# Reordering the first expert turn, two searches, and the turns and routes between rounds of a routed layer

## The chip, the cores and the metric

The kernel runs on one core of one Trainium2 chip, in one launch. The metric is the device time in microseconds. PE is the matrix engine (TensorE), DVE the vector engine, ACT the scalar engine, POOL is GpSimd, SP issues transfers.

## The reference, cut to what matters

Four stages follow each other, each an attention over a context of 1,444 rows and a feed-forward layer, all added to `x` (16 x 100 x 128, float32). The change lies wholly in the first stage's feed-forward layer: four routed rounds over 1,600 tokens, 16 experts, one expert a token.

```python
def _unipool_layer(xt, router, W1, W2):          # xt (1600, 128), W1 (16, 128, 512), W2 (16, 512, 128)
    probs = jax.nn.softmax(xt @ router, axis=-1)
    w, idx = jnp.max(probs, axis=-1), jnp.argmax(probs, axis=-1)
    def body(acc, params):
        w1, w2, i = params
        h = jax.nn.silu(xt @ w1) @ w2
        return (acc + jnp.where(idx == i, w, 0.0)[:, None] * h, None)
    ...
xt, _ = jax.lax.scan(step, xt, routers)          # four rounds, each fed by the one before
# and for the three later attentions: k = ctx @ wk + bk, v = ctx @ wv, in the third with
# rms_norm of k over each head of 8
```

## The kernel before, in words

`l0_round` is one routed round; it is called four times, and each call is a block of its own with a barrier behind it. A round sorts the tokens by their expert. DVE counts them with a scan, POOL writes the rows to a DRAM buffer at their sorted places with 16 indirect DMAs (`sorted`), waits, and loads them back in seven groups of four blocks of 128 rows (`xs_in`). For each of the 28 blocks PE runs `up` (four matmuls into `ph`), ACT a Silu, PE `down` (four matmuls into `py`, with an expert number that PE loads from memory), DVE `keep`. DVE also copies the expert's first weights to `w1` (`weigh`). A group has to be transposed first: PE `turn(i)` into `pt`, DVE `turned_in(i)` to `xsT`. POOL writes each finished group out, and at the end fetches all rows back with 16 indirect DMAs (gathers), four for each quarter of the tokens (`fetched[g]`). DVE multiplies a quarter by its gates (`scale(g)`), PE turns it (`turn_back(g)`), ACT copies it to `k.xnT` (`keep_turned(g)`), PE multiplies it with the next router (`route(g)`), and DVE makes the choice (`pick(g)`, six small operations). The fourth round has no next router (`more` is false): its rows are added to `x` instead.

The same rounds also make, as filler, the keys and values of the context for the three later attentions (`KeyMaker`): each round does 4 of the 16 batches, two early (before the expert blocks) and two late. The values of the early pair come first, then their keys; the values of the late pair stand between the expert blocks (`values_between`), their keys behind them. The keys of a batch are 12 units on PE (`keys_pe`, x = 0 to 11): three raw projections of layer 3 into `ph` and `py`, then three norms and projections of layers 1 and 2 over the banks of `py` and `pr`. ACT squares the raw ones, keeps the projections, and makes the inverse norms (`keys_act`, in an order of its own); DVE multiplies (`normals_dve`, three chunks), and searches the largest absolute value of the kept layers 1 and 2 (`largest_dve`, two searches a batch). `keys_freed(b, x)` is PE's wait for the bank of unit x.

The order on each engine is that in which its code is written; each engine issues in order, and nothing reorders it. Between early keys and blocks it was: on PE both batches' keys, a wait for six banks, `turn(0)`, `up(0)`; on DVE `normals` and two searches of each batch, then `weigh(0)`, `turned_in(0)`, the blocks; on ACT keys, then the load of the Silu table. Behind the blocks it was: on PE keys of the first late batch, `turn_back(0)`, keys of the second, then the remaining turns and routes; on DVE `normals`, `scale(0)`, two searches, `normals`, `scale(1)`, `scale(2)`, `pick(0)`, `scale(3)`, `pick(1)` to `pick(3)`.

## Time and profile before

| | us |
|---|---|
| median of 3 runs | 2391.35 (2389.32 to 2392.45) |
| the profiled execution | 2404.29 |
| its span | 2402.5 |
| PE, ACT, DVE, POOL busy | 2112.4, 1443.8, 1321.0, 235.0 |
| mean granted TensorE clock | 0.93 of full speed |

The profiled execution is one run, taken with the profiler on; it stands 12.9 us above the median of the others. The four routed rounds begin at some 190 us of the span and end at some 826 us: they start their expert blocks at 241.4, 399.1, 559.3 and 719.1 us. A timeline row gives the start in us, the duration, engine, line, operation, tile written and tiles read, the count of instructions merged in the row, and in brackets how long the engine idled before it and what ended that. A matmul of float32 shows as two passes.

### The profile page before, as it was taken

The numbers are of one execution on the slowest core, as the hardware profiler recorded it, in microseconds if no ns is written. First come the engines' busy times: TensorE is split into PE (matmuls) and PEld (weight loads), VectorE is DVE, ScalarE is ACT, GpSimd is POOL, SyncE is SP. The second block draws the span as 40 slices with busy tenths as digits, with TensorE's granted clock in tenths as the row PEclk, the third lists the DMA queues.
The fourth block names the chain that finished last, engine by engine and source line by source line (L and its number), as shares of the span: only waits on it lengthen the run. The fifth ranks groups of instructions, "written<-read, shape, count | busy, mean of one in ns | idle before, by whom it ended". The sixth has DMA issues, their size and how long they took to land. (4 is left out here: it accounts for less than half of the span.)

```text
span 2402.5 us, 42615 instructions
## 1 busy us (share of the span) xinstructions
PE 2112.4 (88%) x16862; PEld 1384.1 (58%) x16862; DVE 1321.0 (55%) x1823; ACT 1443.8 (60%) x1784; POOL 235.0 (10%) x305
## 2 busy tenths in 40 slices
PE   5877978979889669999956999997985999997999
PEld 3554855847648346666634666664654666664554
DVE  4653343334343566777557788864456777753333
ACT  2335455445554458888835888885425888885431
POOL 1005033141330400000010000001010000000000
PEclk9988989989989879999967999998987999998999
DMA  5859346255462467777416777742026777742000
GB/s 193 261 173 342 120 145 256 105 205 187 149 249 98 153 158 182 185 185 185 109 41 161 181 184 185 185 108 64 1 43 141 183 185 185 185 117 71 0 8 7
DMA packets 119757, 352.82 MB, mean 147 GB/s; under 512 B 20160, under 2 KB 54846, under 8 KB 118942
## 3 DMA queue, kind: packets, MB, share of 16 engines
q1 hardware_dynamic: 105774, 322.41, 49.2%
q0 software_dynamic: 13776, 27.54, 3.7%
q8 instruction: 144, 2.36, 0.4%
q14 instruction: 63, 0.52, 0.1%
HBM read 257.58 MB, written 91.23 MB: 145 GB/s over the span
## 5 line engine op out<-in xcount | busy, mean ns | idle before, releaser
L960 ACT ACTIVATE a_probs<-a_score 128x1200 f32<-128x1200 f32 x768 | 857.9, 1169 | 177.0 <-PE a_score L873 177.0
L873 PE MATMUL a_score<-a_qstack,a_kstack 128*128 128x400 f32 x2304 | 552.4, 372 | 29.9 <-DVE a_kstack L1031 28.9
L873 PEld LDWEIGHTS a_score<-a_qstack,a_kstack 128*128 128x128 f32 x2304 | 379.5, 190 | 200.2 <-issue 121.6
L835 PE MATMUL a_numer<-a_probs,a_v 128*18 128x200 f32 (+1 forms) x9216 | 471.5, 335 | 0.0
L835 PEld LDWEIGHTS a_numer<-a_probs,a_v 128*18 128x18 f32 (+1 forms) x9216 | 228.6, 97 | 184.4 <-issue 88.4
L1031 DVE TENSOR_TENSOR a_kstack<-a_kraw,a_kstack 64x2888 fp32r<-64x2888 f32 x96 | 303.8, 3164 | 3.1
L1026 DVE CAST a_kstack<-a_kraw 128x2888 fp32r<-128x2888 f32 x90 | 149.8, 1665 | 14.8 <-DVE a_own L1088 8.8
L1040 DVE TENSOR_TENSOR a_qstack<-a_qrep,k_groupmask 128x1600 fp32r<-128x1600 f32 x48 | 87.6, 1826 | 119.6 <-PE a_score L873 119.1
L1684 PEld LDWEIGHTS f0r_ph<-f0r_xsT,f0r_w 128*128 128x128 f32 x896 | 118.7, 198 | 30.6 <-issue 12.5
L1684 PE MATMUL f0r_ph<-f0r_xsT,f0r_w 128*128 128x128 f32 x896 | 122.6, 281 | 9.3 <-DVE f0r_xsT L1872 9.3
L2084 ACT ACTIVATE f_hidden<-f_ph,f_b 128x400 f32<-128x400 f32 x128 | 75.9, 594 | 88.3 <-PE f_ph L2008 80.8
L1695 PE MATMUL f0r_py<-f_w,f0r_hidden 128*128 x896 | 119.6, 277 | 4.6 <-DVE f0r_xs L1843 2.7
L2150 DVE TENSOR_TENSOR f_hidden<-f_hidden,f_pw 128x1600 f32<-128x1600 f32 x32 | 58.1, 1820 | 112.5 <-PE f_pw L2025 112.5
L1773 ACT ACTIVATE f0r_hidden<-f0r_ph 128x512 f32<-128x512 f32 x112 | 66.9, 597 | 84.8 <-PE f0r_ph L1684 84.8
L1695 PEld LDWEIGHTS f0r_py<-f_w,f0r_hidden 128*128 128x128 f32 x896 | 109.0, 192 | 6.9 <-issue 6.9
L1087 DVE TENSOR_SCALAR a_own<-a_numer,k_first 128x200 f32<-128x200 f32 x48 | 20.4, 426 | 150.3 <-PE a_numer L835 150.3
L637 DVE SCALAR_TENSOR_TENSOR kv_made<-f0r_ph,kv_cols,kv_kinv 128x512 f32<-128x512 f32 x32 | 23.9, 750 | 141.7 <-ACT kv_kinv L600 131.2
L1843 DVE COPY f0r_xs<-f0r_py 128x128 f32<-128x128 f32 x112 | 32.6, 291 | 124.6 <-PE f0r_py L1695 124.6
L530 ACT COPY kv_vst<-f0r_pr 128x384 f32<-128x384 f32 x96 | 46.1, 481 | 89.5 <-PE f0r_pr L521 89.5
L2034 PE MATMUL f_py<-f_hidden,f_w 128*128 128x400 f32 x256 | 94.0, 511 | 0.0
L2008 PE MATMUL f_ph<-k_xnT,f_w 128*128 128x400 f32 x256 | 92.3, 507 | 0.0
L1837 DVE COPY f0r_w<-f_w 128x512 f32 x112 | 51.9, 463 | 68.7 <-issue 48.5
(360 smaller groups left out, 2728.1 us busy)
## 6 DMA issues: line engine op xcount, KB each, us to landing
a_kraw<-keys SPq DMA_DIRECT2D x384, 361.0 KB, 6.2
values<-kv_vst SPq DMA_DIRECT2D x32, 1296.0 KB
a_v<-values SPq DMA_DIRECT2D x48, 864.0 KB, 5.8
keys<-kv_made SPq DMA_DIRECT2D x48, 722.0 KB
l0a_ctxT<-in_ctxT SPq DMA_DIRECT2D x16, 722.0 KB, 7.0
kv_ctxT<-in_ctxT SPq DMA_DIRECT2D x16, 722.0 KB, 6.3
l0a_ctx<-in_ctx SPq DMA_DIRECT2D x16, 704.0 KB
l0a_mask<-in_mask_BxSxS_ik SPq DMA_DIRECT2D x16, 564.1 KB
```

The lines of the kernel that those rows point to most:

```text
L835: last = pe.matmul(numer[32 * g:32 * g + PC, p * 2 * SQ:(p + 1) * 2 * SQ], v[0:rows(t), j, t, (2 * g + p) * PC:(2 * g + p + 1) * PC], prob ...
L873: last = pe.matmul(to, kstack[:, j, g * SK + t * 128:g * SK + (t + 1) * 128], qstack[:, j, g * GH:(g + 1) * GH, :], start=True, stop=not s ...
L960: act.activation(probs[:, n % NP, :].rearrange("p (g q) -> p g q", g=SPAN), slot_ps[:, n % 2, :, 0:GQ], ACT.Exp, scale=HSCALE).then_inc(ex ...
L1026: dve.tensor_copy(kstack[:, b % 2, half * KHALF:(half + 1) * KHALF], kraw[:, half, :]).then_inc(k_high, 1)
L1031: dve.tensor_tensor(low, kraw[64:128, half, :], low.bitcast(F32), ALU.subtract).then_inc(k_low, 1)
L1040: dve.tensor_tensor(qstack[:, j, :, :].rearrange("p (g j) q -> p g j q", j=GH), qrep[:, :, b, :].unsqueeze(2).to_broadcast([128, GROUPS, G ...
L1684: last = pe.matmul(ph[:, j, ci * 128:(ci + 1) * 128], w1[:, j, ci * 128:(ci + 1) * 128], xsT[:, s // GB % 2, s % GB, :], start=True, stop= ...
L1695: last = pe.matmul(py[:, j, 0:D], hidden[:, j, ci, :], m.w2[:, bass.ds(ex, 1), ci, :], start=(ci == 0), stop=(ci == FC - 1))
L1773: act.activation(hidden[:, n % 2, :, :], ph[:, n % 2, :].rearrange("p (c q) -> p c q", q=128), ACT.Silu).then_inc(silued, 1)
L2008: pe.matmul(ph[:, m % 3, 0:NTG], w1[:, e, ci * 128:(ci + 1) * 128], k.xnT[:, g * NTG:(g + 1) * NTG], start=True, stop=True).then_inc(up_fu ...
L2034: pe.matmul(py[:, g % 2, 0:NTG], w2[:, e, ci, :], hidden[:, g % 2, e, ci, :], start=(e == 0 and ci == 0), stop=False)
L2084: act.activation(hidden[:, g % 2, e, ci, :], ph[:, m % 3, 0:NTG], ACT.Gelu, bias=b1[:, e, ci:ci + 1]).then_inc(gelued, 1)
```

## The change

It moves `turn(0)` on PE from behind the early keys to a place ahead of unit 4 of the second early batch. The wait for all six banks is dropped, and the first two `up`, `down` and value tiles each wait for their own bank instead. On DVE the two searches of the second early batch go behind the expert blocks, and `weigh(0)` and `turned_in(0)` go ahead of that batch's `normals`. In the first three rounds `turn_back(0)` goes ahead of unit 4 of the last batch's keys, `route(0)` and `turn_back(1)` ahead of its unit 8, `route(1)` ahead of `turn_back(2)`; ACT's copies and DVE's scalings and choices are interleaved to match. ACT's wait ahead of each square is dropped.

```diff
+FIRST_TURN = 4

-    def keys_act(self, act, b, banks):
+    def keys_act(self, act, b, banks, turned=None):
         def raw(x):
             a, m = KCHUNKS[x]
             act.wait_ge(self.raw_full, 3 * b + x + 1)
-            if b:
-                act.wait_ge(self.n_full, 3 * b - 2 + x)
...
         keep(1, 0, 3)
+        if turned is not None:
+            turned(0)
         inverse(0, 4)
         keep(1, 1, 5)
         inverse(1, 6)
         keep(1, 2, 7)
+        if turned is not None:
+            turned(1)
         inverse(2, 8)
...
-    def normals_dve(self, dve, b, banks):
-
-        for ci in range(3):
+    def normals_dve(self, dve, b, banks, chunks=(0, 1, 2)):
+
+        for ci in chunks:
...
             def values_between(u):
-                if u >= 2:
+                if u < 2:
+                    maker.keys_freed(pe, late[0], 2 * C + u)
+                else:
                     pe.wait_ge(maker.v_kept, late[0] * KT + u - 1)
...
-            def keys(b):
+            def keys(b, between={}):
                 for x in range(maker.KU):
+                    for work in between.get(x, ()):
+                        work()
...
-            for b in early:
-                keys(b)
-            for x in range(6):
-                maker.keys_freed(pe, late[0], x)
+            keys(early[0])
+            keys(early[1], {FIRST_TURN: [lambda: turn(0)]})
...
             def up(s, j):
                 pe.wait_ge(w1_ready, s + 1)
-                pe.wait_ge(silued, s + 1)
+                if s < C:
+                    maker.keys_freed(pe, late[0], s)
+                else:
+                    pe.wait_ge(silued, s + 1)
                 pe.wait_ge(xsT_ready, s // GB + 1)
...
             def down(s, j):
                 pe.wait_ge(silued, s + 1 + C)
-                pe.wait_ge(ys_ready, s + 1)
+                if s < C:
+                    maker.keys_freed(pe, late[0], C + s)
+                else:
+                    pe.wait_ge(ys_ready, s + 1)
...
-            turn(0)
             pe.wait_ge(expert_ready, 1)
             groups(pe, group)
...
-            keys(late[0])
-            if more:
-                turn_back(0)
-            keys(late[1])
...
+            keys(late[0])
             if more:
-                route(0)
-                turn_back(1)
+                keys(late[1], {4: [lambda: turn_back(0)], 8: [lambda: route(0), lambda: turn_back(1)]})
+                route(1)
                 turn_back(2)
-                route(1)
                 route(2)
                 turn_back(3)
                 route(3)
+            else:
+                keys(late[1])
...
             maker.keys_act(act, late[0], banks)
-            if more:
-                keep_turned(0)
-            maker.keys_act(act, late[1], banks)
-            for g in range(1, TG if more else 0):
+            maker.keys_act(act, late[1], banks, keep_turned if more else None)
+            for g in range(2, TG if more else 0):
                 keep_turned(g)
...
-            for b in early:
-                maker.normals_dve(dve, b, banks)
-                for n in (1, 2):
-                    maker.largest_dve(dve, b, n)
...
+            maker.normals_dve(dve, early[0], banks)
+            for n in (1, 2):
+                maker.largest_dve(dve, early[0], n)
             weigh(0, 0)
             turned_in(0)
+            maker.normals_dve(dve, early[1], banks)
             groups(dve, group)
+            for n in (1, 2):
+                maker.largest_dve(dve, early[1], n)
...
-            maker.normals_dve(dve, late[1], banks)
-            scale(1)
-            scale(2)
             if more:
+                maker.normals_dve(dve, late[1], banks, (0,))
+                scale(1)
+                maker.normals_dve(dve, late[1], banks, (1, 2))
                 pick(0)
+                scale(2)
+                pick(1)
+                pick(2)
                 scale(3)
+                pick(3)
```

PE at the end of the second early batch's keys in the second round (`f0r1`), before: the projections of layer 1 and 2, then the turn (L1718, `pt` from `xs`), then `up` (L1684), a value tile, `up`, and the load of the expert number ahead of `down`.

```order
L560 MATMUL f0r1_pr<-kv_ctxT,kv_wk 128x420
L568 MATMUL f0r1_pr<-kv_ksq,k_blockavg 128x420
L560 MATMUL f0r1_py<-kv_ctxT,kv_wk 128x512
L560 MATMUL f0r1_pr<-kv_ctxT,kv_wk 128x512
L560 MATMUL f0r1_pr<-kv_ctxT,kv_wk 128x420
L1718 MATMUL f0r1_pt<-k_ident,f0r1_xs 128x128 x4
L1684 MATMUL f0r1_ph<-f0r1_xsT,f0r1_w1 128x128 x4
L521 MATMUL f0r1_pr<-kv_wv,kv_ctxT 128x384
L1684 MATMUL f0r1_ph<-f0r1_xsT,f0r1_w1 128x128 x4
L1692 TENSOR_LOAD f0r1_expert
```

And of the change, from the last raw projections of that batch on (L561 and L569 are the key units, L1684 is now the turn, L1700 `up`):

```order
L561 MATMUL f0r1_py<-kv_ctxT,kv_wk 128x512
L1684 MATMUL f0r1_pt<-k_ident,f0r1_xs 128x128 x4
L569 MATMUL f0r1_pr<-kv_ksq,k_blockavg 128x512
L561 MATMUL f0r1_pr<-kv_ctxT,kv_wk 128x512
L569 MATMUL f0r1_py<-kv_ksq,k_blockavg 128x512
L561 MATMUL f0r1_pr<-kv_ctxT,kv_wk 128x420
L569 MATMUL f0r1_pr<-kv_ksq,k_blockavg 128x420
L561 MATMUL f0r1_py<-kv_ctxT,kv_wk 128x512
L561 MATMUL f0r1_pr<-kv_ctxT,kv_wk 128x512
L561 MATMUL f0r1_pr<-kv_ctxT,kv_wk 128x420
L1700 MATMUL f0r1_ph<-f0r1_xsT,f0r1_w1 128x128 x4
L522 MATMUL f0r1_pr<-kv_wv,kv_ctxT 128x384
```

The turn has moved up by eight key units, and `up` follows the last of them.

PE from the last late batch's keys to the end of the first round (`f0r0`), of the change (L1740 is a turn back, L1568 a route, each of four matmuls):

```order
L561 MATMUL f0r0_py<-kv_ctxT,kv_wk 128x512
L1740 MATMUL f0r0_pt<-k_ident,f0_rows 128x100 x4
L569 MATMUL f0r0_pr<-kv_ksq,k_blockavg 128x512
...
L561 MATMUL f0r0_pr<-kv_ctxT,kv_wk 128x420
L1568 MATMUL f0r0_pt<-f0_router,k_xnT 100x16 x4
L1740 MATMUL f0r0_pt<-k_ident,f0_rows 128x100 x4
L569 MATMUL f0r0_pr<-kv_ksq,k_blockavg 128x420
...
L1568 MATMUL f0r0_pt<-f0_router,k_xnT 100x16 x4
L1740 MATMUL f0r0_pt<-k_ident,f0_rows 128x100 x4
L1568 MATMUL f0r0_pt<-f0_router,k_xnT 100x16 x4
L1740 MATMUL f0r0_pt<-k_ident,f0_rows 128x100 x4
L1568 MATMUL f0r0_pt<-f0_router,k_xnT 100x16 x4
```

Before, the first turn back stood ahead of all twelve units, and all other turns and routes behind them.

DVE at the end of the early keys, second round, before (L637 is `normals`, L643 the searches, L1835 to L1837 `weigh`, L1872 `turned_in`):

```order
L637 SCALAR_TENSOR_TENSOR kv_made<-f0r_py,kv_cols,kv_kinv 128x420
L643 TENSOR_REDUCE k_peak<-kv_made 128x1 x2
L637 SCALAR_TENSOR_TENSOR kv_made<-f0r_ph,kv_cols,kv_kinv 128x512 x2
L637 SCALAR_TENSOR_TENSOR kv_made<-f0r_py,kv_cols,kv_kinv 128x420
L643 TENSOR_REDUCE k_peak<-kv_made 128x1 x2
L1835 TENSOR_LOAD f0r_expert
```

and of the change:

```order
L646 TENSOR_REDUCE k_peak<-kv_made 128x1 x2
L1840 TENSOR_LOAD f0r_expert
L1840 ISA x2
L1842 ISA
L1842 COPY f0r_w<-f_w 128x512
L1873 COPY f0r_xsT<-f0r_pt 128x512
L640 SCALAR_TENSOR_TENSOR kv_made<-f0r_ph,kv_cols,kv_kinv 128x512 x2
L640 SCALAR_TENSOR_TENSOR kv_made<-f0r_py,kv_cols,kv_kinv 128x420
```

The copy to `xsT` now stands ahead of the second batch's `normals`, and the second pair of searches is gone from here.

## Rows read from the trace of the kernel before

**Rows 1.** the page, busy time of each engine over the span

```profile
PE 2112.4 (88%) x16862; PEld 1384.1 (58%) x16862; DVE 1321.0 (55%) x1823; ACT 1443.8 (60%) x1784; POOL 235.0 (10%) x305
```

**Rows 2.** timeline, round three, PE (start, us, operation, count, [idle before it <-releaser])

```profile
548.58 1.02 PE L568 MATMUL f0r_pr<-kv_ksq,k_blockavg 128*128 128x512 f32 x2
...
553.42 1.77 PE L560 MATMUL f0r_pr<-kv_ctxT,kv_wk 128*128 128x512 f32 x4
556.30 0.63 PE L1718 MATMUL f0r_pt<-k_ident,f0r_xs 128*128 128x128 f32 x4 [1.11 <-ACT kv_made L587]
559.28 2.05 PE L1684 MATMUL f0r_ph<-f0r_xsT,f0r_w 128*128 128x128 f32 x8 [2.36 <-DVE f0r_xsT L1872]
...
563.33 1.06 PE L1695 MATMUL f0r_py<-f_w,f0r_hidden 128*128 x8
...
564.87 0.60 PE L1718 MATMUL f0r_pt<-k_ident,f0r_xs 128*128 128x128 f32 x4
...
575.03 0.60 PE L1718 MATMUL f0r_pt<-k_ident,f0r_xs 128*128 128x128 f32 x4
```

**Rows 3.** timeline, same stretch, DVE

```profile
554.99 3.21 DVE L643 TENSOR_REDUCE k_peak<-kv_made 128x1 f32<-128x1444 f32 x2
```

**Rows 4.** timeline, same stretch, ACT

```profile
556.07 1.28 ACT L1765 ACT_TABLE_LOAD   x1
561.37 0.60 ACT L1773 ACTIVATE f0r_hidden<-f0r_ph 128x512 f32<-128x512 f32 x1 [4.02 <-PE f0r_ph L1684]
```

**Rows 5.** windows, round three: busy us, PEclk, DMA share, GB/s

```profile
556.00:566.00 10.00, 7.35 (x43) 6.25 (x44) 4.46 (x8) 3.48 (x6) 0.00 (x0) 0.83 0.73 285
```

**Rows 6.** timeline, round one, last expert block: ACT, then PE

```profile
310.64 0.60 ACT L1773 ACTIVATE f0r_hidden<-f0r_ph 128x512 f32<-128x512 f32 x1 [1.54 <-PE f0r_ph L1684]
...
312.18 1.15 PE L1695 MATMUL f0r_py<-f_w,f0r_hidden 128*128 x8 [0.68 <-DVE f0r_xs L1843]
```

**Rows 7.** loads of sorted rows, round three: POOL issues, first load's landing, all 28

```profile
540.38 5.34 POOL L1611 DMA_DIRECT2D f0r_xs<-sorted  x7 [2.86 <-DMA sorted<-f_rows,f0r_slot]
...
DMA to landing us min/median/max: 3.4/3.4/3.4
...
DMA to landing us min/median/max: 3.4/5.3/8.7
```

**Rows 8.** timeline, round one, DVE behind the expert blocks

```profile
318.89 0.75 DVE L637 SCALAR_TENSOR_TENSOR kv_made<-f0r_ph,kv_cols,kv_kinv 128x512 f32<-128x512 f32 x1 [5.12 <-ACT kv_kinv L600]
...
325.86 0.69 DVE L1882 TENSOR_TENSOR f_rows<-f_rows,f0r_gate 100x512 f32<-100x512 f32 x1 [2.91 <-DMA f_rows<-outputs,f0r_slot]
```

**Rows 9.** timeline, PE: first turn back, then the last one

```profile
326.61 0.66 PE L1731 MATMUL f0r_pt<-k_ident,f_rows 100*128 100x100 f32 x4 [3.55 <-DVE f_rows L1882]
...
345.53 0.90 PE L1731 MATMUL f0r_pt<-k_ident,f_rows 100*128 100x100 f32 x4 [0.59 <-DVEq L1892]
```

**Rows 10.** timeline, POOL gathers: 4th, 8th, 16th of round one; 16th of two, three

```profile
321.11 1.00 POOL L1620 DMA_INDIRECT f_rows<-outputs,f0r_slot  x1 [0.30 <-issue]
...
326.33 1.10 POOL L1620 DMA_INDIRECT f_rows<-outputs,f0r_slot  x1 [0.30 <-issue]
...
336.86 1.00 POOL L1620 DMA_INDIRECT f_rows<-outputs,f0r_slot  x1 [0.30 <-issue]
...
494.19 1.00 POOL L1620 DMA_INDIRECT f_rows<-outputs,f0r_slot  x1 [0.30 <-issue]
...
654.87 1.00 POOL L1620 DMA_INDIRECT f_rows<-outputs,f0r_slot  x1 [0.30 <-issue]
```

**Rows 11.** timeline, DVE: last scaling; last choice of rounds one, two, three

```profile
342.51 0.69 DVE L1882 TENSOR_TENSOR f_rows<-f_rows,f0r_gate 100x512 f32<-100x512 f32 x1
...
348.57 0.23 DVE L1574 TENSOR_REDUCE f0r_top<-f0r_pt 100x4 f32<-100x64 f32 x1 [1.54 <-PE f0r_pt L1565]
...
508.72 0.23 DVE L1574 TENSOR_REDUCE f0r_top<-f0r_pt 100x4 f32<-100x64 f32 x1 [1.54 <-PE f0r_pt L1565]
...
668.00 0.23 DVE L1574 TENSOR_REDUCE f0r_top<-f0r_pt 100x4 f32<-100x64 f32 x1 [1.54 <-PE f0r_pt L1565]
```

More of the change, by code:

```diff
@@ L1671, in _, with turn @@
             values(AHEAD, len(early) * KT)
-            for b in early:
-                keys(b)
-            for x in range(6):
-                maker.keys_freed(pe, late[0], x)
+            def turn(i):
+                pe.wait_ge(xs_in[i], 16)
+                if i >= 2:
+                    pe.wait_ge(xsT_ready, i - 1)
+                for n in range(GB):
+                    last = pe.transpose(pt[:, i % 2, n * 128:(n + 1) * 128], xs[:, i * GB + n, :], k.ident[:, :])
+                last.then_inc(turned, 1)
+            keys(early[0])
+            keys(early[1], {FIRST_TURN: [lambda: turn(0)]})
             if layer == 0:
@@ L1710, in group @@
                     down(BLOCKS - 1, (BLOCKS - 1) % 2)
-            def turn(i):
-                pe.wait_ge(xs_in[i], 16)
-                if i >= 2:
-                    pe.wait_ge(xsT_ready, i - 1)
-                for n in range(GB):
-                    last = pe.transpose(pt[:, i % 2, n * 128:(n + 1) * 128], xs[:, i * GB + n, :], k.ident[:, :])
-                last.then_inc(turned, 1)
-            turn(0)
             pe.wait_ge(expert_ready, 1)
```

6 lines of the change are left out of this document (3 added, 3 removed).

## The prediction

> **What bounds the kernel now.** I read the page first. PE is busy for 88% of the span [rows 1], but this is an average over stages, and the chain of waits at the end of the page lies wholly in the last stage, which the change does not touch. So the four routed rounds have to be read in the timelines, engine by engine. Two places in each round matter: the turn from the early key batches to the expert blocks, and the stretch from the last expert block to the last routing choice.
>
> At the first place PE goes idle. In round three it ends the last early key projection at 555.19 (553.42 + 1.77), waits 1.11 us for ACT before it turns the first group, then waits 2.36 us for DVE's `xsT` copy, and runs the first `up` only at 559.28 [rows 2]. DVE could not copy earlier: behind the last `normals` it had two `largest` searches, 3.21 us, from 554.99 [rows 3]. ACT had its Silu table by 557.35 (556.07 + 1.28), yet started its first Silu at 561.37, after 4.02 us of idling [rows 4]. And the idling cost clock: the mean granted clock over these 10 us is 0.83, so about a third of them stood at 1.2 instead of 2.4 GHz [rows 5], and the first `up` took 2.05 us for its eight passes, where the `down` right after it took 1.06 for as many [rows 2]. The first `down` starts at 563.33, and from `turn(1)` at 564.87 the blocks run in lockstep, one group per 10.16 us up to 575.03 [rows 2]. A block phase that starts earlier by some time therefore ends earlier by the same time, and POOL, which only waits for its outputs, follows.
>
> At the second place three things happen together. PE stands 3.55 us before `turn_back(0)`, since the fetched rows of the first quarter land late, and only then projects the keys of the last batch [rows 9]. POOL issues 16 gathers, 1.30 us apart, the last ending at 337.86 in round one, 495.19 in round two and 655.87 in round three [rows 10]. The choices on DVE come at the very end: the last one starts at 348.57, 508.72 and 668.00 [rows 11].
>
> **The change, part by part.**
>
> 1. *First turn among the early keys, two searches behind the blocks (all four rounds).* In the new order PE turns the first group ahead of unit 4 of the second early batch and goes from the last key unit straight into `up(0)`. I price round three and take it four times, since the others show the same pattern. The four transposes cost 0.63 us [rows 2]; ACT is nearly back to back in the key phase, so I let its end, too, slip by all of this: table ready at 557.98. `up(0)`, the value tile and `up(1)` are then done or nearly done at full clock. Silu 0 runs 557.98 to 558.58 (0.60). A `down` starts some time behind its Silu, because PE first loads the expert number from memory: in the last block of round one the Silu ended at 311.24 and the `down` started at 312.18, so 0.94 us [rows 6]. That gives 559.52 for `down(0)` instead of 563.33, a gain of 3.81. Bounds: if only the wait for `xsT` goes, 2.36; if the 0.94 hides behind other work, 4.75. I take 3.8, since each of its pieces has a row; four rounds give **15.2** (9.4 to 19.0).
>
> The price for it is hidden: the two searches (3.21 us) now stand behind the last block, where DVE idles 5.12 us before its first `normals` of a late batch [rows 8]. If that cover were gone, the late keys would start up to 3.2 us later. `turned_in(0)` now stands ahead of the second early `normals`, and so behind the landing of the first sorted rows: the load is issued at 540.38 and lands 3.4 us later, 543.8 [rows 7]; unit 4 starts at 548.58 [rows 2]. This leaves 4.8 us. The first expert weight copy moves too, to a place where DVE idles.
>
> 2. *Turns and routes among the last batch's keys (rounds one to three; round four has no next router).* The 3.55 us before `turn_back(0)` are now filled with the first four key units. But this alone ends nothing earlier: the last quarter of the rows sets the end, as soon as the choices of the first three are out of the way. The fourth gather of round one ends at 322.11 (321.11 + 1.00) [rows 10] and DVE starts the scaling that waits for it at 325.86 [rows 8]: 3.75 us to land. With this the last quarter is there at 337.86 + 3.75 = 341.61 in round one. Two more scalings now stand beside gathers; the gather that ran beside `scale(0)` took 1.10 instead of 1.00 [rows 10]. I charge 0.2 for each of the two, which is twice what the row shows: 342.0. Then 0.69 for the scaling [rows 11]. From the last `turn_back` to its choice nothing is moved: 345.53 to 348.57, so 3.04 [rows 9, 11]. The last choice starts at 342.0 + 0.69 + 3.04 = 345.7 instead of 348.57, a gain of 2.8. By the same steps round two has 495.19 + 3.75 + 0.4 + 3.73 = 503.1 instead of 508.72, 5.6, and round three 655.87 + 7.88 = 663.75 instead of 668.00, 4.2. Sum **12.7**. Lower bound: nothing shows when the last quarter landed, only that `scale(3)` started at 342.51 [rows 11] without a wait. If that was the landing, the gain is 348.57 - 342.51 - 3.73 = 2.3 in round one, and no more than that is sure in the others: 7. Upper bound, without the charge of 0.4: 14. I stay at 12.7, since 3.75 was measured while key writes were under way as well.
>
> The Trainium skill, "SBUF — State Buffer", section "Who interferes with whom", speaks against this part: a VectorE instruction with two SBUF inputs takes part of a port pair shared with GpSimd, whose work then blocks for the whole instruction. By it each moved scaling would hold POOL for its full length instead of for the tenth that the row shows.
>
> 3. *ACT's wait on `n_full` ahead of the squares goes.* PE issues in order, so by the time a raw projection is there this wait has long been met. Nothing, and at most the wait's own issue: 0.
>
> Sum: 15.2 + 12.7 = 27.9 us. The profiled execution took 2404.29 (span 2402.5) and would take 2376.4; it stands 12.9 above the median of the runs, 2391.35, so I state the time against the median: **2363.5**.
>
> **The rivals.**
>
> - *Forecast, both parts work:* 2358 to 2375, chance 0.66.
> - *Only half of it comes* (0.17): ACT's table load or a new wait for weights holds the first block (9.4), and the last choice keeps its old distance to `scale(3)` (7). 2391.35 - 16.4 = 2375. For it: PE's, DVE's and ACT's waits at this place end within some 3 us of each other, so a new order can uncover another one. Against it: ACT's 4.02 us of idling [rows 4] end on nothing but the `up`.
> - *The tail gives nothing* (0.06): key writes from SP, now 3 us nearer to the gathers, delay the last landing by some 4 us, or the choices queue up on DVE. 2391.35 - 15.2 = 2376.
> - *POOL blocks for whole DVE instructions* (0.05): two scalings of 0.69 and four two-input operations of the first two choices, 0.25 each, would hold the gathers by 2.4 us a round instead of 0.4. Three rounds cost 6 us more: 2369.5. For it: 1.10 instead of 1.00 [rows 10]. Against it: the excess is 0.10 and not 0.69. (This is the rule of "SBUF — State Buffer" in the Trainium skill, named above.)
> - *Slower: the first turn stalls the early keys* (0.03). PE's new wait for the first sorted rows stands ahead of eight key units, and ACT and DVE queue behind them. It decides from 4.8 us of further lateness on, and each us above that costs one us a round. To be slower than 2396 it must eat 27.9 + 4.8 in four rounds, 8.2 each, so a landing 3.4 + 4.8 + 8.2 = 16.4 us after the issue; the slowest of all 28 took 8.7 [rows 7]. At 18 us: 2391 - 28 + 4 x 9.8 = 2402.
> - *The order is changed in the code but not on the engines* (0.03): the rows of order speak against it. 2391.
>
> **How the numbers follow.** A measurement tells about 0.2%, 4.8 us, from no change. All but the last two cases are faster by more: 0.94; 0.03 stays within 0.2%, 0.03 is slower. The two parts' lower bounds give 2375, their upper ones 2358. With about 3 us for the spread of the runs, and some room because the stretches of half clock will fall elsewhere in all later stages, the range is 2351 to 2378. It leaves out the last two cases.
>
> **What would show it.** In the changed profile: no DVE search between the last early `normals` and the first block; `up(0)` within 1 us of the last key unit; first Silu right behind the table load; `down(0)` to `turn(1)` unchanged, and 10.16 us per group. Behind the blocks: key units up to the first turn back without the 3.55 us of idling; the last `scale` waiting for the gather, and some 3.7 us from its start to the last choice. It is wrong if PE idles before the first turn in the early keys, if gathers stand more than 1.4 us apart, or if the last scaling starts later than 4.5 us after the last gather's end.

## The result and the profile after

| | before | changed |
|---|---|---|
| median, in turn (9 runs each) | 2389.32 | 2378.29 (2374.31 to 2389.09) |
| ratio, with 95% interval | 1 | 0.9962 (0.9945 to 0.9980) |
| the profiled execution, its span | 2404.29, 2402.5 | 2387.27, 2385.6 |

The change is faster by 9 us (0.0038 x 2389), where 27.9 were forecast; the median lies 0.3 us above the range. Two later comparisons of the same kernel gave 0.9979 and 0.9982, so it is 4 to 9 us. That the median came within 0.3 us of the range is luck of this comparison: in the other two it was 2383.77 and 2382.10.

**The first turn** (round three of the changed kernel; timeline: first PE, then ACT; [rows 2, 4] answer to it).

```profile
543.06 0.60 PE L1684 MATMUL f0r_pt<-k_ident,f0r_xs 128*128 128x128 f32 x4
543.50 1.02 PE L569 MATMUL f0r_pr<-kv_ksq,k_blockavg 128*128 128x512 f32 x2
...
548.35 1.76 PE L561 MATMUL f0r_pr<-kv_ctxT,kv_wk 128*128 128x512 f32 x4
549.95 1.05 PE L1700 MATMUL f0r_ph<-f0r_xsT,f0r_w 128*128 128x128 f32 x8
553.85 0.88 PE L522 MATMUL f0r_pr<-kv_wv,kv_ctxT 128*128 128x384 f32 x2 [2.85 <-DMA kv_ctxT<-in_ctxT]
554.57 1.05 PE L1700 MATMUL f0r_ph<-f0r_xsT,f0r_w 128*128 128x128 f32 x8
555.46 1.10 PE L1714 MATMUL f0r_py<-f_w,f0r_hidden 128*128 x8
556.40 0.81 PE L522 MATMUL f0r_pr<-kv_wv,kv_ctxT 128*128 128x384 f32 x2
557.04 0.60 PE L1684 MATMUL f0r_pt<-k_ident,f0r_xs 128*128 128x128 f32 x4
...
550.99 1.28 ACT L1772 ACT_TABLE_LOAD   x1
552.28 0.60 ACT L1780 ACTIVATE f0r_hidden<-f0r_ph 128x512 f32<-128x512 f32 x1
```

The order did what it should: PE goes from the last key unit straight into `up(0)`, which takes 1.05 us in place of 2.05, and the first Silu starts 0.01 us behind its table load. The 4.02 us of ACT's idling are gone. But a new wait stands there: the first value tile of the late pair needs its context, which SP loads behind the keys' writes, and PE stands 2.85 us for it (2.30 in round two). So `down(0)` comes 2.58 us behind its Silu (552.88 to 555.46), where 0.94 was forecast. What the DMA engines do then (windows of the same kernel: busy us of each engine, PEclk, DMA share, GB/s):

```profile
544.00:552.00 8.00, 7.00 (x24) 3.56 (x22) 2.97 (x5) 7.33 (x12) 0.00 (x0) 1.00 1.01 402
552.00:556.00 4.00, 2.15 (x15) 1.92 (x16) 0.43 (x1) 1.69 (x4) 0.00 (x0) 1.00 1.02 413
```

A share of 1.01 means that the DMA engines are full. Over the ten microseconds from the first turn of the kernel before it was 0.73 [rows 5]. But in the eight before them, still among its key units, they were as full (windows, kernel before):

```profile
548.00:556.00 8.00, 7.19 (x18) 2.96 (x16) 3.55 (x5) 7.48 (x13) 0.00 (x0) 1.00 1.02 378
```

So the change did not fill the engines. It moved the first turn and the first blocks into a stretch in which they were full already.

Two more losses stand in other rounds of the changed kernel (round four: PE at the first turn; round one: PE at `down(0)`, then the window behind it).

```profile
696.58 0.66 PE L1684 MATMUL f0r_pt<-k_ident,f0r_xs 128*128 128x128 f32 x4 [1.39 <-DMA f0r_xs<-sorted]
...
248.97 2.07 PE L1714 MATMUL f0r_py<-f_w,f0r_hidden 128*128 x8 [2.49 <-issue]
...
249.00:252.00 3.00, 3.00 (x10) 2.40 (x11) 0.29 (x1) 0.00 (x0) 0.00 (x0) 0.50 0.75 287
```

In round four PE waits 1.39 us among the early keys for the first sorted rows, one of the signs by which the forecast said it would be wrong. In round one PE idles 2.49 us before `down(0)`, and behind that the granted clock is 0.50, which is 1.2 GHz: the `down` takes 2.07 us for its eight passes, and from `down(0)` to `turn(1)` it is 3.14 us. In the other three rounds it is 1.58 to 1.65, against 1.54 before.

**Behind the blocks** (round two of the changed kernel; timeline: PE, DVE, POOL's 4th, 8th and 16th gather, SP).

```profile
483.56 0.56 PE L1740 MATMUL f0r_pt<-k_ident,f_rows 100*128 100x100 f32 x4 [0.32 <-DVE f_rows L1889]
...
491.37 0.93 PE L1740 MATMUL f0r_pt<-k_ident,f_rows 100*128 100x100 f32 x4 [3.31 <-DVE f_rows L1889]
...
482.81 0.69 DVE L1889 TENSOR_TENSOR f_rows<-f_rows,f0r_gate 100x512 f32<-100x512 f32 x1 [2.96 <-DMA f_rows<-outputs,f0r_slot]
...
490.63 0.69 DVE L1889 TENSOR_TENSOR f_rows<-f_rows,f0r_gate 100x512 f32<-100x512 f32 x1 [3.33 <-DMA f_rows<-outputs,f0r_slot]
...
501.79 0.69 DVE L1889 TENSOR_TENSOR f_rows<-f_rows,f0r_gate 100x512 f32<-100x512 f32 x1
505.60 0.22 DVE L1577 TENSOR_REDUCE f0r_top<-f0r_pt 100x4 f32<-100x64 f32 x1 [3.12 <-PE f0r_pt L1568]
...
478.00 1.01 POOL L1623 DMA_INDIRECT f_rows<-outputs,f0r_slot  x1 [0.31 <-issue]
...
483.22 1.15 POOL L1623 DMA_INDIRECT f_rows<-outputs,f0r_slot  x1 [0.30 <-issue]
...
493.80 1.00 POOL L1623 DMA_INDIRECT f_rows<-outputs,f0r_slot  x1 [0.31 <-issue]
...
478.10 3.06 SPq L656 DMA_DIRECT2D keys<-kv_made  x3
481.21 1.36 SPq L515 DMA_DIRECT2D kv_ctxT<-in_ctxT  x1
```

PE's wait before the first turn back is down from 3.55 [rows 9] to 0.32, but 3.31 us stand before the second. Its rows land only at 490.63, 6.26 us behind the end of the 8th gather (483.22 + 1.15). Three key writes and a context load, 722 KB each, were issued from 478.10 on; in a run below (`hold_context`), where the context load alone is held back, these rows are there 3.4 us earlier. In before_again, a second execution of the kernel before, they land as late; the old order did not ask for them yet. Four key units, the choices and the last scaling queue behind it. The last scaling starts at 501.79 without any wait, 7.0 us after the last gather's end: the forecast said 4.15 (3.75 + 0.4), and named 4.5 as the point from which it would be wrong. It is not the landing that is late. The last gather lands 2.5 us behind its issue at 493.80 (the trace's line for that one gather):

```profile
DMA to landing us min/median/max: 2.5/2.5/2.5
```

So the last quarter's rows were there at 496.3, 1.5 us behind the end of their gather, and waited 5.5 us for DVE. From the start of the last scaling to the last choice it is 3.81 us, as forecast (3.73).

**What stood in the rows of before.** The profiled execution of before has nine stalls of ACT, 12.5 us together, put down to nothing in the program. Three of them (timeline, ACT):

```profile
376.85 0.61 ACT L580 ACTIVATE kv_ksq<-f0r_py,kv_cols 128x420 f32<-128x420 f32 x1 [1.44 <-remote]
...
496.63 0.61 ACT L596 ACTIVATE kv_klog<-f0r_pr,kv_eps 128x420 f32<-128x420 f32 x1 [1.53 <-remote]
...
656.49 0.61 ACT L596 ACTIVATE kv_klog<-f0r_pr,kv_eps 128x420 f32<-128x420 f32 x1 [1.91 <-remote]
```

They lie in the key phases of all four rounds. Four of them, 4.75 us, stand between a first gather and the last choice, where part 2 took its rows; none stands in the rows of part 1, but in rounds two to four some stand ahead of them, where unit 4 also came 3 to 4 us later than in before_again. None of the 19 profiles taken later, of this kernel or another, has one. In the next table `part1_alone` and the rows below it are experiments described further down. It takes three stretches out of each trace: from a round's first scatter (POOL) to `turn(1)`; from the first gather to the start of the last choice; and the routed part, from the first scatter of round one to the first gather of round four.

| kernel (one profile each) | scatter to turn(1), rounds 1 to 4 | gather to last choice, rounds 1 to 3 | routed part |
|---|---|---|---|
| before, the one read | 49.3 47.9 48.0 48.6 | 31.5 34.2 33.0 | 597.4 |
| before_again | 49.5 44.6 45.3 44.7 | 30.1 30.2 30.6 | 579.9 |
| changed | 47.9 42.5 43.3 42.5 | 30.9 31.6 31.4 | 575.4 |
| change_third | 46.5 42.4 43.2 42.2 | 31.8 31.5 32.4 | 575.1 |
| part1_alone | 46.5 46.5 43.4 41.7 | 30.1 32.1 32.2 | 577.8 |
| part2_alone | 49.5 44.5 46.9 44.5 | 31.1 30.9 31.5 | 584.0 |
| later_third | 46.0 41.1 42.7 41.4 | 30.0 30.0 30.2 | 566.5 |
| half_keys_before | 51.5 44.5 46.9 44.6 | 31.5 31.1 31.2 | 586.5 |
| half_keys_part1 | 45.1 41.1 41.7 41.0 | 31.7 29.9 29.8 | 565.6 |
| xs_late_before | 51.5 44.5 47.6 44.8 | 30.8 31.3 31.3 | 586.9 |
| xs_late_part1 | 46.3 41.3 42.7 42.3 | 30.1 30.3 32.4 | 570.5 |

A single profile tells a stretch to within some microseconds: the later turn (explained below) has a routed part of 566.5 us here and of 571.7 and 572.1 in two other profiles, and the first scatter of round one stands anywhere from 194.1 to 204.2 us.

The tail is the stretch from the first gather to the last choice. In another execution of the kernel before (before_again) it is 30.1 to 30.6 us in every round, and in `waits_alone`, which has the same order there, 30.2 to 31.1. The forecast's last choice comes 345.7 - 317.1 = 28.6 us behind the first gather (4th gather 321.11, its first 4.0 earlier). So only 1.5 to 2.5 us a round were to be had, not 2.8, 5.6 and 4.2. The rows of before_again, round two, also show what bounds this tail (DVE's last scaling, then the landing of the 8th gather, issued at 477.42):

```profile
492.37 0.69 DVE L1882 TENSOR_TENSOR f_rows<-f_rows,f0r_gate 100x512 f32<-100x512 f32 x1 [0.16 <-DMA f_rows<-outputs,f0r_slot]
...
DMA to landing us min/median/max: 7.1/7.1/7.1
```

Without the stalls, the last scaling of the old order already waits for its own rows (0.16 to 0.22 us, until 3.5 us behind the last gather), so only what follows it could shrink: 6.0 us there, 3.8 in the change. The second quarter already lands 5.8 to 6.6 us behind its gather.

### The profile page after: what moved, and what is told of

Its sections match the earlier page's. It is cut to its first block and busy times, and to the rows that moved or that the text cites. A ratio compares the mean times of both kernels' runs of the same rounds, so it can differ in the third digit from the quotient of the medians.

```text
span 2385.6 us, 42561 instructions
## 1 busy us (share of the span) xinstructions
PE 2108.9 (88%) x16862; PEld 1381.1 (58%) x16862; DVE 1322.3 (55%) x1823; ACT 1444.2 (61%) x1784; POOL 235.1 (10%) x305
## 3 DMA queue, kind: packets, MB, share of 16 engines
q1 hardware_dynamic: 105774, 322.41, 49.5%
## 5 line engine op out<-in xcount | busy, mean ns | idle before, releaser
L876 PE MATMUL a_score<-a_qstack,a_kstack 128*128 128x400 f32 x2304 | 552.6, 372 | 29.9 <-DVE a_kstack L1034 28.9
L1029 DVE CAST a_kstack<-a_kraw 128x2888 fp32r<-128x2888 f32 x90 | 149.9, 1665 | 14.5 <-DVE a_own L1091 8.8
L1700 PEld LDWEIGHTS f0r_ph<-f0r_xsT,f0r_w 128*128 128x128 f32 x896 | 115.7, 193 | 21.0 <-issue 1.9
L1700 PE MATMUL f0r_ph<-f0r_xsT,f0r_w 128*128 128x128 f32 x896 | 119.2, 276 | 0.0
L522 PE MATMUL f0r_pr<-kv_wv,kv_ctxT 128*128 128x384 f32 x192 | 79.5, 496 | 5.9 <-DMA kv_ctxT<-in_ctxT 5.9
```

Of the source, the lines that this page charges most:

```text
L522: pe.matmul(bank[:, 0:3 * D], self.ctxT[:, b % 2, t * 128:(t + 1) * 128], self.wv[:, :, :], start=True, stop=True).then_inc(self.v_full, 1)
L876: last = pe.matmul(to, kstack[:, j, g * SK + t * 128:g * SK + (t + 1) * 128], qstack[:, j, g * GH:(g + 1) * GH, :], start=True, stop=not s ...
L1029: dve.tensor_copy(kstack[:, b % 2, half * KHALF:(half + 1) * KHALF], kraw[:, half, :]).then_inc(k_high, 1)
L1700: last = pe.matmul(ph[:, j, ci * 128:(ci + 1) * 128], w1[:, j, ci * 128:(ci + 1) * 128], xsT[:, s // GB % 2, s % GB, :], start=True, stop= ...
```

## The experiments

Ratios are to the kernel before, run in turn on the same chip, five rounds.

**Each part by itself.** `part1_alone` undoes the turns and routes of the last batch, `part2_alone` makes only these; both keep ACT's wait on `n_full`. `change_again` is the change once more. `waits_alone` is the kernel before without that wait.

```diff
 part1_alone: as the change, but in rounds one to three
-                keys(late[1], {4: [lambda: turn_back(0)], 8: [lambda: route(0), lambda: turn_back(1)]})
+                turn_back(0)
+                keys(late[1])
...
 waits_alone: as before, but
-            if b:
-                act.wait_ge(self.n_full, 3 * b - 2 + x)
```

> The kernel before with the first part alone (first turn among the early keys, two searches behind the expert blocks, the waits for single banks). Theory 'late landings' (the loads of the context for the late value tiles now land after the blocks begin): from unit 4 of the second early batch to turn(1) it saves 1.5 to 4 us a round as in the changed kernel, with a wait of PE for kv_ctxT of 1 to 3 us ahead of the first value tile, so about 10 us in all, ratio 0.996. Rival 'my sum holds and something else took the time': 15 us, ratio 0.9935, and no wait for kv_ctxT.

> The kernel before with the second part alone (turns and routes among the last batch's keys, in rounds one to three). Theory 'late landings': scale(1) waits for its gather, which lands over 6 us after its issue, so unit 8 of the late keys and all choices come late, and from the first gather to the next round's slot 0.6 to 2.6 us a round are saved, 4 to 6 us in all, ratio 0.998. Rival 'my sum holds': 12.7 us, ratio 0.9947.

> The kernel before without ACT's wait for n_full ahead of the squares, and nothing else. Theory 'the wait costs nothing' (as predicted): ratio 1.000 within 0.1%, and ACT still shows its 9 stalls of 0.2 to 2.1 us that the trace puts down to 'remote', 12.5 us in all. Rival 'the wait made these stalls': they are gone and 3 to 7 us are saved, ratio 0.998.

> The changed kernel once more, with a second profile. Theory 'the start differs from one execution to the next': the first slot of round one, at 197.8 us before and 204.2 in the first profile of the change, moves by several us again, while the lengths of the rounds (157.1, 152.5, 153.1 us from slot to slot) stay within 1 us. Rival 'the change itself makes the start longer': the slot stands at 204 again. Ratio near 0.996 in both.

Measured: part 1 alone 0.9981 (0.9968 to 0.9994), 4.5 us; part 2 alone 1.0007 (0.9996 to 1.0019); the wait alone 1.0005 (0.9991 to 1.0018); the change 0.9979 (0.9964 to 0.9995). So part 2 brings nothing and part 1 a third of its 15.2. Both came out below what was expected of them, 10 and 4 to 6 us. In the trace of part 1 alone the four stretches from unit 4 to `turn(1)` are 10.0 us shorter than in before_again, but the stretches ahead of them are 4.1 longer and the tails 3.6 (one profile each): in round three its last quarter landed 5.5 us behind the gather. The wait costs nothing, and it does not make ACT's stalls either: part 2 alone and part 1 alone keep it and show none. `waits_alone`, in which the stalls were expected to stand, shows none as well.

> The kernel before, unchanged, with a second profile. Theory 'my rows came from an unusual execution': ACT's stalls that the trace puts down to 'remote' (9 in the first profile, 12.5 us in all) are gone or lie elsewhere, the profiled execution is near 2387 instead of 2404, from first gather to next slot it takes some 39 us in all three rounds (first profile: 39.6, 42.3, 41.3), and from slot to unit 4 of the second early batch 28.2 in rounds two to four (first profile: 31.7, 31.7, 32.2). Rival 'these stalls belong to the kernel before and the change took them away': the first profile's numbers come again. Ratio 1.000.

0.9993 (0.9982 to 1.0004): what two sets of runs of one kernel differ by. Its profile is the second row of the table.

**The second quarter's turn behind the last keys** (`later_turn`, repeated as `later_again` and `later_third`).

```diff
-                keys(late[1], {4: [lambda: turn_back(0)], 8: [lambda: route(0), lambda: turn_back(1)]})
+                keys(late[1], {4: [lambda: turn_back(0)], 8: [lambda: route(0)]})
+                turn_back(1)
...
 and on DVE
-                maker.normals_dve(dve, late[1], banks, (0,))
-                scale(1)
-                maker.normals_dve(dve, late[1], banks, (1, 2))
+                maker.normals_dve(dve, late[1], banks)
                 pick(0)
+                scale(1)
```

> The changed kernel with turn_back(1), ACT's copy of it and scale(1) behind the last late batch's keys instead of ahead of their unit 8. Theory 'late landings': in the change scale(1) starts 15.6 to 17.0 us after the first gather and the third quarter of the keys, the normals and all choices queue behind it, so that the last scaling starts at 26.8 to 28.7. With the keys free of it the last scaling waits for its own gather, some 23.5 us after the first, and 3.5 to 4.5 us a round are saved, 11 to 13 in all: ratio to the kernel before 0.993 (the change: 0.998). Rival 'the gathers bound the tail anyway': the last scaling stays at 27 us, ratio 0.998.

**The context's load ahead of two of the keys' writes** (`context_first`; `later_and_context` has both edits).

```diff
     def keys_sp(self, sp, b, ahead=None):
         out(1)
+        if ahead is not None:
+            sp.wait_ge(self.k_full, 6 * b + 6)
+            self.load_context(sp, ahead)
         out(3)
         out(2)
```

> The changed kernel, but SP issues the load of the context for the first late batch ahead of the writes of layers 3 and 2 of the first early batch instead of behind them. Theory 'late landings': PE's waits for kv_ctxT ahead of the first value tile (2.3, 2.9, 0.8 us in rounds two to four, in the second profile 3.7, 3.3, 1.7) are gone, and from unit 4 to turn(1) it takes 12.3 us instead of 13.5 to 17.2 in rounds two and three: 4 to 7 us, ratio 0.9955. Rival 'traffic only changes places': the first sorted rows land later instead, and turn(0) stalls PE, ratio 0.998.

> Both edits in one kernel. If they are independent, the gains add up: ratio 0.990 (0.988 to 0.992). Rival: the second edit only shifts traffic, ratio 0.993.

Measured: later_turn 0.9951 (0.9932 to 0.9970), context_first 0.9977 (0.9962 to 0.9992), both together 0.9983 (0.9970 to 0.9997). The first helps, though less than the 0.993 expected; its last scaling starts 26.0 to 26.3 us after the first gather where 23.5 was expected. The second doesn't help, and with it the first edit's gain is not seen either; the two do not add up to the 0.990 expected. PE's wait for the context is indeed gone, but the wait only moved (context_first, round two, timeline, ACT and PE):

```profile
389.98 0.69 ACT L586 ACTIVATE kv_made<-f0r_py,kv_cols 128x512 f32<-128x512 f32 x1 [2.87 <-DMA keys<-kv_made]
...
391.30 1.53 PE L522 MATMUL f0r_pr<-kv_wv,kv_ctxT 128*128 128x384 f32 x2 [2.49 <-ACT kv_made L586]
```

ACT now waits 2.87 us for a key write to free its buffer (there are four), and PE waits for ACT. That pointed to the sum of the transfers in place of the order of two of them. In 48 us around the early keys of round three before_again moves this much (its DMA view):

```profile
DMA packets 4080, 13.90 MB, mean 290 GB/s; under 512 B 751, under 2 KB 911, under 8 KB 4078
```

By an estimate from the 402 GB/s of the windows above, that is 34.6 us of full engines out of 48. The Trainium skill, "DMA: Bandwidth & Descriptors", section "Where 436 GB/s comes from", gives 435 GB/s as the ceiling of the sixteen ports; the fullest window above, 413, lies under it.

**Half the bytes in the keys' writes**, in before, in part 1 alone and in the change.

```diff
-        self.keys = {n: nc.dram_tensor(f"keys{n}", (B, 128, SK), F32, kind="Internal").ap() for n in (1, 2, 3)}
+        self.keys = {n: nc.dram_tensor(f"keys{n}", (B, 128, SK // 2), F32, kind="Internal").ap() for n in (1, 2, 3)}
-            sp.dma_start(self.store.keys[layer][b], self.made[:, at, :])
+            sp.dma_start(self.store.keys[layer][b], self.made[:, at, 0:SK // 2])
...
```

The edit leaves out the second half of every batch's keys. The later attentions read the written half twice, so the output differs, and the edit serves the experiment alone. All three kernels have it, so they are compared with each other.

> The kernel before, but only the first 722 of every 1444 columns of the keys are written to memory, and the attentions read those columns twice (the second half of the keys is a copy of the first: this part of the result differs). Each write of keys falls from 722 to 361 KB, 2.2 MB less in a key stretch that moves 13.9 MB in 48 us. Theory (the transfers of the key stretch set its end as soon as TensorE and ScalarE get there sooner): the kernel before has its first turn behind the keys and loses little to transfers, so this run stands at 0.998 to 1.000 of before, and from the second early batch's fifth unit to the first turn it still takes 16.2 to 16.5 us. Rival (transfers are of no account): the same here; this run is the base of the next two.

> Part 1 alone, with the same halved writes of keys. Theory: with the transfers out of the way the first turn among the keys brings what was forecast, 3.8 us a round: from the second early batch's fifth unit to the second turn 12.0 to 12.8 us in each round instead of 13.3 to 17.9, no wait for the context above 0.5 us in rounds two and three, and this run stands 0.005 to 0.007 under half_keys_before in the ratio (12 to 16 us). Rival (the forecast's 3.8 was wrong by itself: the chain of Silu, table and first expert block is longer than its rows): the difference stays at 0.002 to 0.003, some 5 us, and the units of rounds two and three still take 15.5 us or more.

> The change, with the same halved writes of keys. Theory (the second quarter of the last choices' rows lands late because the writes of keys and the context's load run against its gather): with half the bytes the scaling of the second quarter starts 12.5 to 14.5 us after the first gather instead of 15.6 to 17.0, TensorE's idle time ahead of its turn falls from 3.3 to 1 to 2 us, and part 2 then brings 1 to 4 us over half_keys_part1. Rival (the gather is late by itself, through POOL's sixteen gathers behind each other): the second quarter's scaling stays at 15.6 to 17 us, and the run stands where half_keys_part1 does.

> The change with the second quarter's turn, copy and scaling behind the last late batch's keys, once more. Theory (TensorE no longer waits at the ninth unit for rows that have not landed): 0.994 to 0.997 of before, as in the first run of it, and under the change in its own runs. Rival (the first run's 0.9951 was luck of its executions): 0.998, as the change itself in its second comparison.

Measured: 0.9990 (0.9972 to 1.0008), 0.9924 (0.9897 to 0.9950), 0.9908 (0.9883 to 0.9933), and later_again 0.9964 (0.9946 to 0.9981). With the transfers thinned part 1 brings 0.0066, 15.8 us, as much as the forecast's 15.2; the two intervals leave some 7 us to either side. The traces say the same. From unit 4 to `turn(1)` it takes 12.2, 12.5, 12.0 and 12.0 us (before 16.3 [rows 2], forecast 561.06 - 549.21 = 11.9; the changed kernel 14.7, 14.6, 13.5, 12.3). One expectation missed: PE still waits 1.80 us for the context in round two. What the change brings over part 1 here, 0.0016, is within the noise. The rows of half_keys_part1, round three (timeline: PE, ACT):

```profile
538.25 0.89 PE L522 MATMUL f0r_pr<-kv_wv,kv_ctxT 128*128 128x384 f32 x2 [0.39 <-DMA kv_ctxT<-in_ctxT]
538.97 1.05 PE L1704 MATMUL f0r_ph<-f0r_xsT,f0r_w 128*128 128x128 f32 x8
540.68 1.15 PE L1718 MATMUL f0r_py<-f_w,f0r_hidden 128*128 x8 [0.67 <-ACT f0r_hidden L1786]
...
539.14 0.60 ACT L1786 ACTIVATE f0r_hidden<-f0r_ph 128x512 f32<-128x512 f32 x1
```

539.14 + 0.60 to 540.68 is 0.94, to the hundredth what [rows 6] said. The second quarter's scaling in half_keys_change comes 14.5 to 15.6 us behind the first gather (16.6 to 16.7 in the changed kernel), outside the 12.5 to 14.5 expected in two of the three rounds: half the key bytes take off 0.3 to 0.6 of its lateness, measured against the 13.2 us of hold_context below.

**Five of the seven loads of sorted rows behind the early keys.** They are not needed before the third turn, and the keys' writes stay whole: is it any transfer, or the key writes alone?

```diff
             for i in range(BLOCKS // GB):
+                if i == 2:
+                    pool.wait_ge(maker.k_kept, 6 * early[1] + 6)
                 pool.dma_start(xs[:, i * GB:(i + 1) * GB, :],
...
-                        sp.wait_ge(xs_in[GROUPED - 1], 16)
+                        sp.wait_ge(xs_in[1], 16)
```

> The kernel before, with the last five of the seven loads of sorted rows (256 KB each) issued only when the second early batch's keys are kept, and SP's wait ahead of the context's load set on the second of these loads in place of the last. Both theories: before has its first turn behind the keys and waits for no transfer there, so 0.998 to 1.001 of before; the base of the next run.

> Part 1 alone with the same five loads behind the keys. Theory (the sum of the transfers in the key stretch sets its end, whatever they carry): 1.3 MB less is 3.2 us at 400 GB/s, the wait for the context falls from 2 to 4.5 us to under 1.5 us, from the fifth unit of the second early batch to the second turn 12.0 to 14.0 us in rounds two to four, and it stands 0.004 to 0.006 under xs_late_before. Rival (only the key writes and their ring of buffers count): as part 1 alone, 0.002 to 0.003 under xs_late_before, 15.5 us or more in rounds two and three.

> The change with the second quarter's turn behind the last late batch's keys and the same five loads behind the early keys. Theory: both losses are gone, 0.991 to 0.994 of before, under later_again by 0.002 to 0.004. Rival (the key writes alone, or the loads now late for their turns: TensorE would wait for sorted rows at the third turn): 0.995 to 0.998.

Measured: 1.0003 (0.9984 to 1.0022), 0.9959 (0.9941 to 0.9978), 0.9946 (0.9927 to 0.9966). Part 1 is now worth 0.0044, 10.5 us, in place of 4.5; the two intervals overlap, so the times alone do not settle it. The traces do. From unit 4 to `turn(1)` it takes 13.1, 12.6, 12.7 and 12.6 us, with no wait for a context in any round. In rounds two and three xs_late_later has 12.7 and 12.8. With all loads and whole key writes in place this stretch took 12.2 to 17.9 us in these rounds, over ten profiles, and only one of the twenty values (12.2) is as short. So the sum counts, whatever it carries. xs_late_later missed what was expected of it, 0.991 to 0.994, by little; whether the two edits add up stays open, as its interval holds both answers.

**The next round's context held back** behind the second quarter's gathers, in the change, beside the change and the later turn.

```diff
+                    if more and b == late[0]:
+                        sp.wait_ge(fetched[1], 16 * BG)
                     if b + 2 < B:
                         maker.load_context(sp, b + 2)
```

> The change, with SP's load of the next round's first context (722 KB) held back until the second quarter's gathers have landed. Theory (transfers issued ahead of the gathers make the second quarter late): 722 KB are 1.8 us at 400 GB/s, so its scaling starts 14.2 to 15.2 us after the first gather instead of 15.6 to 17.0, TensorE idles 1 to 2 us before the second turn back instead of 3.3, and from the first gather to the next round's first scatter it takes 38.0 to 39.0 us instead of 38.7 to 40.8; time 1 to 4 us under change_third. Rival (the gather is slow by itself): scaling still at 15.6 or more, no gain.

> The change itself, beside the others. Both theories: 0.996 to 0.998 of before; from the first gather to the next round's first scatter 38.7 to 40.8 us.

> The change with the second quarter's turn behind the last keys. Theory (TensorE's wait at the ninth unit costs the tail 1 to 2 us a round): 38.0 to 38.5 us from the first gather to the next first scatter, and 2 to 5 us under change_third. Rival (no difference): within 1 us of change_third.

Measured: 0.9993 (0.9979 to 1.0006), 0.9982 (0.9970 to 0.9995), 0.9965 (0.9950 to 0.9979). The lateness moved on to the next two quarters (hold_context, round two, timeline, DVE):

```profile
484.14 0.68 DVE L1891 TENSOR_TENSOR f_rows<-f_rows,f0r_gate 100x512 f32<-100x512 f32 x1
...
490.73 0.69 DVE L1891 TENSOR_TENSOR f_rows<-f_rows,f0r_gate 100x512 f32<-100x512 f32 x1 [1.17 <-DMA f_rows<-outputs,f0r_slot]
...
497.74 0.69 DVE L1891 TENSOR_TENSOR f_rows<-f_rows,f0r_gate 100x512 f32<-100x512 f32 x1 [2.02 <-DMA f_rows<-outputs,f0r_slot]
```

In rounds one and two the second quarter is scaled 13.2 us behind the first gather in place of 16.6, earlier than expected and without a wait. So SP's context load did make it late. But the third now waits 1.17 and the fourth 2.02, and no time is gained: the held load runs against them. The later turn, beside it, is 4.2 us under the change (2377.88 against 2382.10), of which the spread of the runs leaves some 3.6 us to either side; in its three comparisons it has 0.9951, 0.9964, 0.9965, the change 0.9962, 0.9979, 0.9982. It is the version to take. PE no longer waits inside the keys for a quarter that has not landed (later_third, round two: DVE, then POOL's first and last gather):

```profile
483.27 1.29 DVE L1888 TENSOR_TENSOR f_rows<-f_rows,f0r_gate 100x512 f32<-100x512 f32 x2
...
491.15 0.69 DVE L1888 TENSOR_TENSOR f_rows<-f_rows,f0r_gate 100x512 f32<-100x512 f32 x1 [0.96 <-DMA f_rows<-outputs,f0r_slot]
...
464.98 1.06 POOL L1621 DMA_INDIRECT f_rows<-outputs,f0r_slot  x1 [2.27 <-DMA outputs<-f0r_xs]
...
485.14 0.99 POOL L1621 DMA_INDIRECT f_rows<-outputs,f0r_slot  x1 [0.30 <-issue]
```

Here the last scaling does wait for its gather, as the forecast wanted it, and shows what the landing costs in this order: 491.15 - 486.13 = 5.0 us, where it was 3.5 in before_again. SP issues the last batch's key writes from 14.6 to 18.2 us after the first gather here, among the last gathers, and from 19.6 to 22.7 in before_again; that this is the cause is argued, not isolated. With it the last choice is 30.0 us behind the first gather, against 30.1 to 30.6 in before_again: even the best order of part 2 gains at most 0.4 us a round on that tail.

## Why the prediction was right and wrong

*Right, and shown.* The direction; the order on the engines (no search between, `up(0)` behind the last key unit, Silu behind its table load, and from `down(0)` to `turn(1)` 1.58 to 1.65 us in three of four rounds where 1.54 stood before); the size of part 1, 3.8 us a round, once the transfers are thinned; the 3.8 from the last scaling to its choice; ACT's wait at nothing (1.0005).

*Part 1, 15.2 forecast, 4.5 measured alone.* The step that failed is "`up(0)`, the value tile and `up(1)` are then done or nearly done": the value tile was not, since the late pair's context had not landed (waits of 2.30 and 2.85 us in rounds two and three of the change, up to 4.52 in part1_alone). With it the 0.94 from Silu to `down` became 2.15, 3.54, 2.58 and 1.27 us in the four rounds. The forecast checked the landing of the sorted rows [rows 7], but not that of the context, which had some 4 us more to land while PE waited for DVE.

Three smaller terms were wrong beside it. The 0.94 was taken from the last block of round one, where the forecast's own rows of round three have 563.33 - 561.97 = 1.36 at this place [rows 2, 4]; where the Silu waits for nothing and the engines are still full, as in round one of the change, 2.15 remain, and 0.94 to 1.54 with half the key bytes. The load of the expert number from memory stands there in the code; that it is what the full engines slow is argued, not shown. "This leaves 4.8 us" for the sorted rows held only in the execution with the stalls, where unit 4 of round three came 31.7 us after the first scatter: in before_again it comes at 28.0 to 28.3 in rounds two to four and the rows land at 27.0 to 28.9, so that in round four nothing is left, and the changed kernel waits 1.39 us there. And a clock that falls was not priced: 1.6 us in round one behind PE's 2.49 us of idling.

*Part 2, 12.7 forecast, nothing measured.* Two steps failed. First, the times of the last choices, 348.57, 508.72 and 668.00 [rows 11], were those of an execution with ACT's stalls: its three tails are 7.8 us longer than those of before_again, of which the stalls inside them are 4.75. Second, "the last quarter of the rows sets the end, as soon as the choices of the first three are out of the way": they were not, because the second quarter, whose turn now stands inside the keys, lands 5.2 to 7.2 us behind its gather under SP's writes and holds PE for 2.3 to 4.3 us (three profiles of the change). The last quarter itself lands 1.5 to 3.1 us behind its gather there, sooner than the 3.75 of the sum, and waits for DVE. The rival "the tail gives nothing" named SP's key writes and the queue on DVE as the cause, and had a chance of 0.06.

*The reference point.* "it stands 12.9 above the median of the runs, 2391.35, so I state the time against the median" took the excess for something outside the sum. The routed part is 597.4 us in that execution and 579.9 in before_again. Of these 17.5 us, 7.8 lie in the tails from which part 2 was read. The rest lies between the first scatters and unit 4, where it made the cover for the sorted rows look larger.

*The other rivals.* "POOL blocks for whole DVE instructions" is out: the gather beside `scale(0)`, which stands where it stood, took 1.15 us, the two beside the moved `scale(1)` took 1.00 (round two of the change), and from the 4th to the 16th it is 15.80 us where it was 15.75 [rows 10]. The Trainium skill ("SBUF — State Buffer", "Who interferes with whom") has the shared port pair as an exclusive lock; it lets a VectorE instruction with two SBUF inputs contend only with a GpSimd instruction that reads SBUF, a condition that the forecast left out. The measurement decides: 0.00 to 0.15 us here and not 0.69, though this sets two gathers 1.46 us apart, over the 1.4 that the forecast named, and one gather a round of later_third took 1.47 to 1.49 beside two scalings. "The first turn stalls the early keys" came true in small: 1.39 us in round four of the change, and none in the other three.

## What to carry to other kernels

When a change lets compute arrive earlier, list for each thing it meets there when that was issued and when it landed, and the DMA share of the stretch; near 1, work moved forward can find its data late, and moving one transfer can move the wait. Look at that share in the stretch into which the work goes, not in the one that it leaves. Thin the traffic in an experiment to see what the change is worth by itself. Do not put an engine's turn for data inside work that has nothing to do with it unless the data is there: behind the filler it costs less. And before a sum is made of waits, look for waits that nothing in the program explains: here a second profile of the same kernel would have taken most of part 2 away, and the cover of 4.8 us with it.

## What the runs showed of the hardware beside that

The same landing has many prices. In the change a quarter of the gathered rows came 3.7 to 3.8 us (first), 5.2 to 7.2 (second) and 1.5 to 3.1 (last) behind the end of its last gather; with the later turn the last took 4.5 to 5.0. A context of 722 KB landed up to 13.9 us behind the end of its issue (380.13 to 394.00, part1_alone), with 8.3 as the median of that run's page. PE's idling costs twice where the granted clock falls behind it: after the 4.52 us of waiting in part1_alone the next eight-pass `up` took 1.92 us in place of 1.05. It fell behind 2.49 us of idling in round one of the change, and did not behind 2.85 us in round three, where the next `up` took 1.05. ACT's stalls put down to "remote" remain without a cause; no run here made them come back.
